# Final layer norm of a graph and expert layer: early reloads, sums and squares in place of batch statistics, loop written out

## What was changed

Groups 0 and 1 of `yn` and `x_sb` get homes in the buffers that held the expert rows (`lst`, `keys`), and SyncE loads them once all weights have been split, while the experts run; the expert rows go into the space of `yn` and `x_sb` of groups 0 and 1. Group 2 is reloaded after the last expert product, group 3 when group 0's expert rows have landed, the others as groups are mixed. The second add of `mix` also gives the sum of its output; `bn_stats` and four of the small operations go. ScalarE takes the squares of y minus mean with an accumulated sum (its elementwise output goes to PSUM, unused), then root and normalising as before. `finish` of the group before now stands between a group's sums and its reciprocal. All loops of the stage are written out. The last group is finished and stored in a part of four tiles and one of three.

```diff
+        ahead = ((lst[:, 0:GR * F], lst[:, GR * F:2 * GR * F]), (keys[0][:, 0:GR * F], keys[1][:, 0:GR * F]))
+        natural = [(yn[:, g * GR:(g + 1) * GR, :], x_sb[:, g * GR:(g + 1) * GR, :]) for g in range(NT // GR)]
+        ob = natural[0:2]
+        own = ahead + natural[2:]
...
             for g in range(NT // GR):
                 if g >= 2:
-                    pool.wait_ge(s_used, (g - 1) * GR)
+                    pool.wait_ge(s_y, (g - 1) * 2 * GR)
...
-            reload(0, 0)
-            reload(1, 1)
-            with sp.Fori(1, NT // GR // 2) as g:
-                for h in range(2):
-                    sp.wait_ge(s_used, (g * 2 + (h - 1)) * GR)
-                    reload(g * 2 + h, h)
-                    put(g * 2 + (h - 2))
...
+            sp.wait_ge(s_wlo, X)
+            sp.wait_ge(s_parked, 16)
+            for g in range(2):
+                reload(g)
+            sp.wait_ge(s_ffn, NCH + 2)
+            reload(2)
+            sp.wait_ge(s_ob[0], 32)
+            reload(3)
+            for g in range(4, NT // GR):
+                sp.wait_ge(s_y, (g - 3) * 2 * GR)
+                reload(g)
+                put(g - 4)
+            for g in range(NT // GR - 4, NT // GR - 1):
+                put(g)
+            ending = own[NT // GR - 1][0]
+            for k, (a, b) in enumerate(((0, 4), (4, GR - 1))):
+                sp.wait_ge(s_fin, NT // GR + k)
+                sp.dma_start(out[(NT - GR + a) * NP:(NT - GR + b) * NP, :].rearrange("(t p) f -> p t f", p=NP), ending[:, a:b, :]).then_inc(s_out, 16)
...
                 for u in range(GR):
                     dve.wait_ge(s_y, g * 2 * GR + u + 1)
-                    V.scalar_tensor_tensor(rows(g * GR + u), ob[h][1][:, u, :], share[:, 1, DS(g * GR + u, 1)],
-                                           rows(g * GR + u), ALU.mult, ALU.add).then_inc(s_y, 1)
-                for u in range(GR):
-                    V.bn_stats(stats[:, u, :], rows(g * GR + u)).then_inc(s_used, 1)
+                    V.scalar_tensor_tensor(own[g][0][:, u, :], ob[g % 2][1][:, u, :], share[:, 1, g * GR + u:g * GR + u + 1],
+                                           own[g][0][:, u, :], ALU.mult, ALU.add,
+                                           accum_out=mean[:, g * GR + u:g * GR + u + 1]).then_inc(s_y, 1)
+                dve.wait_ge(s_y, (g + 1) * 2 * GR)
+                V.tensor_scalar(shift[:, cols], mean[:, cols], -1.0 / F, None, ALU.mult).then_inc(s_v3, 1)
...
+            def root(g):
+                cols = slice(g * GR, (g + 1) * GR)
+                dve.wait_ge(s_std3, g + 1)
+                V.reciprocal(rstd[:, cols], var[:, cols]).then_inc(s_v3, 1)
+                dve.wait_ge(s_v3, g * 3 + 2)
+                V.tensor_tensor(mean[:, cols], shift[:, cols], rstd[:, cols], ALU.mult).then_inc(s_v3, 1)
...
+            for g in range(NT // GR):
+                mix(g)
+                if g:
+                    finish(g - 1, 0, GR, g - 1)
+                root(g)
+            finish(NT // GR - 1, 0, 4, NT // GR - 1)
+            finish(NT // GR - 1, 4, GR, NT // GR)
...
+            for g in range(NT // GR):
+                cols = slice(g * GR, (g + 1) * GR)
+                act.wait_ge(s_v3, g * 3 + 1)
                 for u in range(GR):
+                    t = g * GR + u
+                    if g:
+                        act.wait_ge(s_sqr, t - GR + 1)
+                    A.activation(ps[:, u, 0:F], own[g][0][:, u, :], ACT.Square, bias=shift[:, t:t + 1],
+                                 accum_out=var[:, t:t + 1]).then_inc(s_sqr, 1)
+                act.wait_ge(s_sqr, (g + 1) * GR)
+                A.activation(var[:, cols], var[:, cols], ACT.Sqrt, bias=eps[0:NP, :], scale=1.0 / F).then_inc(s_std3, 1)
+                act.wait_ge(s_v3, g * 3 + 3)
```

More of the change, by code:

```diff
@@ L234, in prog @@
         reach = listed[0:1, 0:NCH * X].rearrange("p (j e) -> p j e", e=X)
-        homes_of_o = ((lst[:, 0:GR * F], lst[:, GR * F:2 * GR * F]), (keys[0][:, 0:GR * F], keys[1][:, 0:GR * F]))
-        ob = [[o.rearrange("p (t n) -> p t n", t=GR) for o in pair] for pair in homes_of_o]
+        ahead = ((lst[:, 0:GR * F], lst[:, GR * F:2 * GR * F]), (keys[0][:, 0:GR * F], keys[1][:, 0:GR * F]))
+        ahead = [[o.rearrange("p (t n) -> p t n", t=GR) for o in pair] for pair in ahead]
+        natural = [(yn[:, g * GR:(g + 1) * GR, :], x_sb[:, g * GR:(g + 1) * GR, :]) for g in range(NT // GR)]
+        ob = natural[0:2]
+        own = ahead + natural[2:]
         started = area[0:1, 2560:2560 + NCH * X].rearrange("p (j e) -> p j e", e=X)
@@ L280, in prog @@
         s_whi, s_wlo, s_parked = sem("s_whi"), sem("s_wlo"), sem("s_parked")
-        s_back = [sem(f"s_back{u}") for u in range(2)]
+        s_back = [sem(f"s_back{u}") for u in range(NT // GR)]
         s_store = [sem(f"s_store{u}") for u in range(2)]
         s_ob = [sem(f"s_ob{h}") for h in range(2)]
-        s_used, s_y, s_v3, s_std3, s_sh3, s_norm, s_fin, s_xb = (
-            sem(n) for n in ("s_used", "s_y", "s_v3", "s_std3", "s_sh3", "s_norm", "s_fin", "s_xb"))
+        s_sqr, s_y, s_v3, s_std3, s_sh3, s_norm, s_fin, s_xb = (
+            sem(n) for n in ("s_sqr", "s_y", "s_v3", "s_std3", "s_sh3", "s_norm", "s_fin", "s_xb"))
         block = ctx.enter_context(nc.Block())
@@ L508, in _, with reload @@
                              ew2[e, :, :].rearrange("(a p) n -> p a n", p=128)).then_inc(s_stg[home[e]], 16)
[L510 to L515, removed]
+            def reload(g):
+                rows = slice(g * GR * NP, (g + 1) * GR * NP)
+                for tile, home_d in zip(own[g], (yn_d, xb_d)):
+                    sp.dma_start(tile, home_d[rows, :].rearrange("(t p) f -> p t f", p=NP)).then_inc(s_back[g], 16)
@@ L517, in put @@
             def put(g):
                 sp.wait_ge(s_fin, g + 1)
-                sp.dma_start(out[DS(g * (GR * NP), GR * NP), :].rearrange("(t p) f -> p t f", p=NP),
-                             yn[:, DS(g * GR, GR), :]).then_inc(s_out, 16)
-            reload(0, 0)
-            reload(1, 1)
-            with sp.Fori(1, NT // GR // 2) as g:
-                for h in range(2):
-                    sp.wait_ge(s_used, (g * 2 + (h - 1)) * GR)
-                    reload(g * 2 + h, h)
-                    put(g * 2 + (h - 2))
@@ L530, in _ @@
[L530 to L537, removed]
@@ L538, in _ @@
-            sp.wait_ge(s_out, 16 * (NT // GR + 2))
+                sp.dma_start(out[g * GR * NP:(g + 1) * GR * NP, :].rearrange("(t p) f -> p t f", p=NP), own[g][0]).then_inc(s_out, 16)
+            sp.wait_ge(s_wlo, X)
[10 more added lines that the diff above has]
+                put(g - 4)
@@ new lines, in _ @@
+            for g in range(NT // GR - 4, NT // GR - 1):
[4 more added lines that the diff above has]
+                sp.dma_start(out[(NT - GR + a) * NP:(NT - GR + b) * NP, :].rearrange("(t p) f -> p t f", p=NP), ending[:, a:b, :]).then_inc(s_out, 16)
+            sp.dma_start(out[(NT - 1) * NP:(NT - 1) * NP + 96, :], ending[0:96, GR - 1, :]).then_inc(s_out, 16)
@@ L540, in _ @@
+            sp.dma_start(out[(NT - 1) * NP + 96:, :], ending[96:LAST, GR - 1, :]).then_inc(s_out, 16)
+            sp.wait_ge(s_out, 16 * (NT // GR + 3))
         @block.vector
@@ L962, in _, with mix @@
             dve.wait_ge(s_gam, 32)
[L963 to L970, removed]
+            def mix(g):
+                cols = slice(g * GR, (g + 1) * GR)
+                dve.wait_ge(s_back[g], 32)
+                dve.wait_ge(s_ob[g % 2], g // 2 * 32 + 32 + (32 if g == NT // GR - 1 else 0))
@@ L971, in mix @@
                 for u in range(GR):
-                    V.scalar_tensor_tensor(rows(g * GR + u), ob[h][0][:, u, :], share[:, 0, DS(g * GR + u, 1)],
-                                           rows(g * GR + u), ALU.mult, ALU.add).then_inc(s_y, 1)
+                    V.scalar_tensor_tensor(own[g][0][:, u, :], ob[g % 2][0][:, u, :], share[:, 0, g * GR + u:g * GR + u + 1],
+                                           own[g][0][:, u, :], ALU.mult, ALU.add).then_inc(s_y, 1)
                 for u in range(GR):
@@ L975, in mix @@
                     dve.wait_ge(s_y, g * 2 * GR + u + 1)
-                    V.scalar_tensor_tensor(rows(g * GR + u), ob[h][1][:, u, :], share[:, 1, DS(g * GR + u, 1)],
-                                           rows(g * GR + u), ALU.mult, ALU.add).then_inc(s_y, 1)
-                dve.wait_ge(s_y, g * 2 * GR + 2 * GR)
-                apart(dve)
-                for u in range(GR):
-                    V.bn_stats(stats[:, u, :], rows(g * GR + u)).then_inc(s_used, 1)
-                dve.wait_ge(s_used, g * GR + GR)
@@ L983, in mix @@
[L983 to L988, removed]
@@ L989, in mix @@
-                V.scalar_tensor_tensor(var[:, cols], var[:, cols], F / 4, shift[:, cols], ALU.mult, ALU.add).then_inc(s_v3, 1)
+                    V.scalar_tensor_tensor(own[g][0][:, u, :], ob[g % 2][1][:, u, :], share[:, 1, g * GR + u:g * GR + u + 1],
[3 more added lines that the diff above has]
```

(26 more changed lines are left out.)

## The program it belongs to

```python
x = x + gnn(layernorm(x), src, dst, W1, b1, W2, b2)
x = x + ffn(layernorm(x), ...)
# the end of ffn, with its own input xn = layernorm(x):
y = xn + sum over the two chosen experts of topk_w * expert_out
mu = mean(y); var = var(y)                        # over the 256 features
ffn = (y - mu) / sqrt(var + 1e-5) * gamma + beta
```

## Where the time went without the edit

| | before |
|---|---|
| time, median of 3 runs (lowest to highest) | 1624.7 us (1618.55 to 1625.24) |
| profiled execution, its own time | 1623.71 us |
| profiled execution, span | 1622.0 us |
| VectorE busy, 1520 to 1600 us | 74.1 of 80 us |
| DMA, 1540 to 1580 us | 346 and 328 GB/s in two stretches of 20 us |
| DMA, 1440 to 1480 us (experts) | 115 GB/s, 40% busy |

### Profiler output for the unedited kernel

One profiled execution on the slowest core, in us unless ns is written; L12 is line 12 of the kernel. 1 busy time (PEld: TensorE's weight loads), 2 busy tenths in 40 slices (PEclk: granted clock), 3 DMA queues, 4 the chain that ended last, 5 costly groups with the idle time before them and its releaser, 6 DMA issues.

```text
span 1622.0 us, 34486 instructions
## 1 busy us (share of the span) xinstructions
PE 1225.6 (76%) x9827; PEld 808.3 (50%) x9827; DVE 1215.3 (75%) x2052; ACT 969.4 (60%) x1989; POOL 577.6 (36%) x561
## 2 busy tenths in 40 slices
PE   3058229999999999999999976124999999999000
PEld 2045115555555555555555576123777777777000
DVE  8999977777777777777776445997677677777598
ACT  6646866666666666666666660176676667667122
POOL 2000036444444444443442026011565555554210
PEclk8579659999999999999999955576999999999555
DMA  8012441110011111111111016275443434443895
GB/s 228 0 44 81 122 146 47 40 39 28 29 40 40 38 40 40 31 35 40 40 38 32 0 61 216 89 257 173 121 122 115 117 117 121 116 116 112 279 335 183
DMA packets 112056, 156.88 MB, mean 97 GB/s; under 512 B 11780, under 2 KB 92187, under 8 KB 111844
## 3 DMA queue, kind: packets, MB, share of 16 engines
q1 hardware_dynamic: 78410, 93.81, 18.1%
q0 software_dynamic: 15936, 45.91, 9.0%
q10 hardware_dynamic: 17602, 15.87, 4.4%
HBM read 114.07 MB, written 41.46 MB: 96 GB/s over the span
## 4 chain that ended last, share of the span: by engine, by line
PE 66%; DVE 21%; DMA 5%; issue 3%; ACT 3%; SPq 1%; DVEq 0%; ACTq 0%; POOL 0%; POOLq 0%
PE ps L1270 34%; PE ps L1359 9%; PE ps L1260 9%; PE ps L1371 8%; DVE keys L644 4%; DVE keys L643 4%; PE ps L1307 2%; PE ps L1300 2%; DMA arena<-xb_d 1%; PE ps L1349 1%; DVE stats L619 1%; ACT arena L1150 1%; ACT arena L1162 1%; DVE arena L670 1%; DVE arena L976 1%
## 5 line engine op out<-in xcount | busy, mean ns | idle before, releaser
L1270 PE MATMUL ps<-arena 128*128 128x512 f16 x2548 | 654.7, 380 | 0.0
L1105 ACT ACTIVATE arena<-ps 128x512 f16<-128x512 f32 x637 | 378.8, 596 | 235.1 <-PE ps L1260 233.0
L720 DVE TENSOR_TENSOR arena<-kp,arena 128x1664 f16<-128x1664 f16 x196 | 224.6, 1146 | 121.4 <-PE ps L1260 65.5
L1270 PEld LDWEIGHTS ps<-arena 128*128 128x128 f16 x2548 | 222.8, 98 | 151.6 <-issue 1.3
L1260 PEld LDWEIGHTS ps<-arena 128*128 128x128 f16 x2548 | 196.0, 98 | 146.1 <-DVE arena L720 4.1
L1260 PE MATMUL ps<-arena 128*128 128x128 f16 x2548 | 246.7, 220 | 3.8 <-DVE arena L720 3.8
L1162 ACT ACTIVATE arena<-ps,arena,back 128x128 f32<-128x128 f32 x452 | 180.2, 449 | 114.5 <-PE ps L1359 90.0
L720 DVE TENSOR_TENSOR arena<-listed,arena 128x1664 f16<-128x1664 f16 x196 | 232.4, 1186 | 0.0
L1359 PE MATMUL ps<-arena 128*128 128x128 f16 x2712 | 195.0, 222 | 6.1 <-DVE arena L922 5.8
L1359 PEld LDWEIGHTS ps<-arena 128*128 x2712 | 174.0, 98 | 24.7 <-issue 9.0
L1371 PE MATMUL ps<-arena 128*128 x904 | 167.4, 327 | 8.1 <-DVE arena L929 7.8
(11 more groups left out here) (257 smaller groups left out, 1528.3 us busy)
## 6 DMA issues: line engine op xcount, KB each, us to landing
keys<-in_L_ffn_w_dram SPq DMA_DIRECT2D x44, 512.0 KB, 3.6
arena<-in_L_ffn_b_dram ACTq DMA_DIRECT2D x113, 128.0 KB, 3.3
arena<-y_d SPq DMA_DIRECT2D x101, 128.0 KB, 2.3
arena<-in_L_ffn_w_dram SPq DMA_DIRECT2D x16, 512.0 KB, 10.1
y_d<-arena SPq DMA_DIRECT2D x49, 128.0 KB, 1.8
yn_d<-arena SPq DMA_DIRECT2D x1, 6272.0 KB, 20.0
xb_d<-arena SPq DMA_DIRECT2D x1, 6272.0 KB, 19.9
arena<-yn_d SPq DMA_DIRECT2D x7, 896.0 KB, 8.0
```

Source lines behind the costliest of these rows:

```text
L720: last = V.tensor_tensor(hot[:, part, :].rearrange("p g (v w) -> p g v w", w=4), values.rearrange("p (g v w) -> p g v w", g=1, w=4).to_bro ...
L1105: A.activation(aT[:, g, :], ps[:, (u * NG + g) % 3, :], ACT.Copy).then_inc(s_at, 1)
L1270: last = T.matmul(ps[:, 3 + u, :], aT[:, g, j * 128:(j + 1) * 128], yk[:, g * 4 + j, :], start=g == j == 0, stop=g == NG - 1 and j == 3)
```

## On the chip

New time over old: 0.9862, so faster.

The change makes the kernel 1.4% faster: 1599.15 us, the median of 4 runs (1595.63 to 1601.69), against 1622.21 us, also the median of 4 (1618.55 to 1625.24), for the kernel before, run beside it. The ratio is 0.9862, 95% interval 0.984 to 0.9885. The profiled executions have spans of 1599.5 and 1622.0 us.

What follows compares the result with a forecast made beforehand. The prediction took a short wait for scatter and expert rows, then VectorE's seven groups, to set the end. Gains of 5 us (start), 1.3 (VectorE) and 1 (last store) made 7.3 us: 1617 us, range 1609.5 to 1624.5.

Steps and rivals of the forecast that it cites:

- The sum: Whole kernel: gains of 5 + 1.3 + 1 = 7.3 us, giving 1617 us; faster had chance 0.46.
- VectorE's period: Final stage, time per group on VectorE: 5.76 + 0.8 + 0.3 + 4.8 + 1.1 = 12.8 us, seven times 89.6.
- VectorE's accumulated sum: Accumulator reads added to the mix: up to 0.19 us per tile, 1.3 us a group; 0.8 taken.
- The squares: ScalarE, only after the mix: seven times about 0.5 us plus 0.19 us for the accumulator, 4.8 us on the chain.
- Root and reciprocal: Behind the squares in each group of the final stage: 1.1 us on the chain.
- The gain on VectorE is mostly spent waiting for ScalarE: Final stage: VectorE's groups plus the last group's ending take 95.9 instead of 97.2 us, only 1.3 gained.
- The way to a slower kernel: Both accumulator reads at full price, squares at 0.588 us: period 14.3 us, time 1628 us; slower had chance 0.10.
- The start: Start of the final stage: with two groups' reloads gone, scatter and first expert rows come about 5 us earlier.
- The ending: Last group: four tiles' normalising 2.3 us, then its two-part pass 4.0 us; the smaller last store gives back about 1 us.

## Review

### Why the prediction was wrong

The main cause of the measured 22 to 23 us: in the final stage VectorE's seven groups took 77.8 us instead of 97.1, from the first add of expert rows (`mix`) to the last add of x (`finish`). 16.8 of these 19.3 us belong to the move of the statistics, since with batch statistics put back in the changed kernel the stretch took 94.65 us and the kernel 1613.88 us. The statistics left VectorE, and from the second group on the work that replaced them on ScalarE lies wholly beneath a VectorE pass that was there already, the finish of the group before. The other 2.5 us no run separates into the new order, the written-out loop and the two-part ending. The traces show a part: in the kernel before VectorE waited 0.46 to 0.55 us for ScalarE's root in each of the seven groups, with batch statistics put back behind the new order only in the first (0.37 us); against that, the new order leaves a wait of 2.14 us for the last group's normalising.

- **The sum: 1617 us forecast, 1599.15 measured, below the range of 1609.5 to 1624.5.** The direction was right, the gain forecast a third of the measured one. The term that failed is VectorE's period, the time per group: 12.8 us forecast, 10.2 measured, a miss of 18 us over seven groups. Of the 2.6 us per group, 1.6 lie in squares, root and reciprocal, put one after another at 5.9 us behind the sums where the trace has 4.27 (3.98 of finish, 0.29 of reciprocal and product), and 0.7 in VectorE's accumulated sum; the rest is spread over the mixing and the small operation.
- **The squares.** Forecast: seven squares of 0.5 us plus an accumulator read of 0.19 us each, 4.8 us on the chain, so longer than the finish of 3.99 us that runs beside them. Measured: the square has 0.459 us and the read 0.186, near enough, but a square starts every 0.49 to 0.51 us, seven take 3.56 us, and with the root they end 0.07 us before the finish does. The error was to add up mean durations. A mean is the time from an instruction's start to its own end; what a row of them costs is the time from start to start. The kernel before showed it: its normalising had a mean of 588 ns, yet seven took 3.55 us, so one started every 0.49 us ((3.55 - 0.59) / 6).

```profile
1609.33 3.55 ACT L1179 ACTIVATE arena<-arena,shift,rstd  x7 [0.61 <-DVE shift L993]
```

  The Trainium skill, page "ScalarE: Activation LUTs", section "What ACT_TABLE_LOAD costs", states that neighbouring ACTIVATEs overlap by about 93 ns; this trace agrees (588 ns against 0.49 us from start to start, about 0.1 us of overlap). The same section states that each per-partition pointer operand adds about 93 ns to an ACTIVATE; no run here shows that by itself, as the square with one pointer (459 ns) and the normalising with two (587 ns) also differ in where their output goes, PSUM and SBUF.
- **VectorE's accumulated sum.** Forecast: 0.8 us a group for the sum that the second add also gives, by analogy with ScalarE's read. Measured: a separate read of 85 ns per tile that overlaps its neighbours almost entirely; seven adds take 2.85 to 2.86 us with it and 2.78 without, so 0.07 us a group. The Trainium skill, page "VectorE: DVE Perf Modes", section "Two Vector instructions with no wait between them", states that an operation with an accumulator output is two instructions; the trace shows the two.
- **Root and reciprocal.** Forecast: 1.1 us behind the squares. Measured: the root is also beneath the finish, and from the finish to the next mix there are only 0.29 us (1579.37 to 1579.66 on the chain), for the reciprocal and one product. Squares, root and reciprocal had been put one after another although the finish stands between sum and reciprocal in program order and covers the first two.
- **"The gain on VectorE is mostly spent waiting for ScalarE"** was therefore false for the second to the seventh group: VectorE waits for nothing between their mixes and reciprocals (19.80 us busy of 20 between 1540 and 1560); only the first group, with no finish to cover its squares, waits 3.94 us. That the danger was real, the changed order shows: with root and reciprocal moved ahead of the finish, VectorE idled 3.94 to 3.95 us in every group, the period was 14.16 us and the time 1618.09 us.
- **The way to a slower kernel** that the prediction named, both accumulator reads at full price and squares as long as the normalising, did not come: both reads overlap, and the squares are shorter. Its sum was also off: its own terms make a period of 13.9 us and some 1625 us, not 14.3 and 1628.
- **The start, from the last scatter to the first mix: 5 us of gain forecast, 3.1 measured.** The expert rows came 2.6 us faster, but the scatter still took 6.08 us (6.52 before) with one group's reload beside it instead of two. With that reload moved away too, the scatter took 2.41 us and the first mix came 3.5 us earlier still. One group's reload of two transfers is enough to hold it up; the gain doesn't scale with the bytes taken away.
- **The ending** was forecast nearly right: the last group's normalising and two-part pass took 6.5 us (6.3 forecast), and from the last add to the end of the span, with the smaller last store, 1.8 us were gained (about 1 forecast).
- **Early loads were not what made the period possible.** With the first two groups' loads put back behind the last expert product, and the third's behind the first expert rows, VectorE kept its period and waited 0.49 us for data, at the last group; the stage was 3.7 us longer, which the total (1599.19 us) doesn't resolve.

### What to carry to other kernels

Price a row of equal instructions by the time from start to start in the timeline, or by a stretch of the chain with its count, not by the mean duration of one. Work moved to an idle engine is free only as far as something on the busy engine stands between its input and its first reader: place such a pass there in program order, and compare both lengths, here 3.87 us of squares and root against 3.97 us of finish. Before a small transfer that a stage waits for, hold back large loads that nobody needs yet: here this made the stage 2.3 us shorter in the trace, which the total (1597.01 against 1599.15 us) doesn't resolve.

### What the runs showed of the hardware

The last 128-row scatter landed in 2.41 us with no reload beside it and in 6.05 to 6.52 us in the five kernels that issued reloads beside it on another queue: 6.05 to 6.12 with one group's 1.8 MB, 6.30 and 6.52 with two groups'. The Trainium skill, page "DMA: Bandwidth & Descriptors", section "Queues, rings and completion order", states that each DMA engine takes turns between queues, and that a semaphore's increment lands only after every earlier write of that engine, across its queues. The longer landing agrees with that; no run here tells which of the two made it.

VectorE's accumulator read cost 10 ns a tile in the row (2.85 against 2.78 us for seven) and ScalarE's some 0.13 us, against busy times of 85 and 186 ns. ScalarE's figure is an estimate: 0.49 us from start to start, less 0.459 - 0.10 for a square that overlaps its neighbour as the normalising does.
